# Queries and keys in device memory with their three parts adjacent, and stack loads with 16 or 48 outer rows

### What does this kernel compute?

```python
q, k, v = jnp.split(jnp.einsum('bsd,ed->bse', x, Wqkv), 3, axis=-1)   # 16 heads of 16
logits = jnp.einsum('bihd,bjhd->bhij', q, k) * scale + pos_bias[None]
attn = jax.nn.softmax(logits, axis=-1)
out = jnp.einsum('bhij,bjhd->bihd', attn, v).reshape(B, S, D)
```

### What was edited?

The part index moves from the outermost to the middle dimension of `d_q` and `d_k`, the stores follow, and a stack load walks the 16 rows of a head outermost, with its parts inside, or 48 adjacent rows where all three parts are read in order. The six groups of 16 rows of a stack then hold the same pairs in another order, the same one in queries and keys. The last line is the new load's address pattern.

```diff
-        d_q = nc.dram_tensor("d_q", (3, H * DH, TOK), BF16, kind="Internal").ap()
-        d_k = nc.dram_tensor("d_k", (3, H * DH, TOK), BF16, kind="Internal").ap()
+        d_q = nc.dram_tensor("d_q", (H * DH, 3, TOK), BF16, kind="Internal").ap()
+        d_k = nc.dram_tensor("d_k", (H * DH, 3, TOK), BF16, kind="Internal").ap()
...
-                sp.dma_start((d_q, d_k)[half][:, e * P:(e + 1) * P, n * 512:(n + 1) * 512].rearrange("r q t -> q r t"),
+                sp.dma_start((d_q, d_k)[half][e * P:(e + 1) * P, :, n * 512:(n + 1) * 512],
...
-                        v = bass.AP(tensor=src.tensor, offset=head * (DH * TOK) + (b * S + part * H * DH * TOK),
-                                    ap=[[step * H * DH * TOK, n], [TOK, DH], [1, S]])
+                        rows_ = [[TOK, n * DH]] if step and n == 3 else [[3 * TOK, DH]] + ([[step * TOK, n]] if n > 1 else [])
+                        v = bass.AP(tensor=src.tensor, offset=head * (3 * DH * TOK) + (b * S + part * TOK), ap=rows_ + [[1, S]])
```

### Where does the old version spend its time?

How to read it: one execution, slowest core, us unless ns; L and a number is a source line. 1 busy time by engine, 2 the same in 40 slices (tenths; PEclk the granted TensorE clock), 3 DMA queues, 4 the chain that set the end, 5 groups by cost and what they waited for, 6 DMA issues and landing times.

```text
span 584.4 us, 15109 instructions
## 1 busy us (share of the span) xinstructions
PE 554.0 (95%) x5555; PEld 325.4 (56%) x5556; DVE 454.3 (78%) x839; ACT 357.5 (61%) x459; POOL 271.3 (46%) x199
## 2 busy tenths in 40 slices
PE   8789998899999999999999999999999999978998
PEld 7674355344444444444444447656766678832486
DVE  3746623799999999999999995789698858378863
ACT  2644665799999999999999993222323232252200
POOL 3074662566666667666766665332533242120200
PEclk9999999899999999999999999999999999999999
DMA  9802554444444444434444400200000000000052
GB/s 236 249 16 85 190 168 166 141 150 149 146 149 146 149 147 147 146 121 128 129 135 147 145 13 3 76 1 1 0 2 1 1 0 2 2 0 1 19 155 82
DMA packets 31791, 54.67 MB, mean 94 GB/s; under 512 B 6028, under 2 KB 20700, under 8 KB 31756
## 3 DMA queue, kind: packets, MB, share of 16 engines
q1 hardware_dynamic: 29632, 53.18, 29.3%
q10 hardware_dynamic: 2124, 1.03, 0.9%
HBM read 45.45 MB, written 8.75 MB: 93 GB/s over the span
## 4 chain that ended last, share of the span: by engine, by line
PE 46%; SPq 21%; DVE 14%; issue 8%; DMA 6%; ACT 4%; POOL 1%; DVEq 0%; ACTq 0%; POOLq 0%
SPq L459 18%; PE ps L1160 8%; PE ps L1148 6%; PE ps L1012 6%; PE ps L1030 5%; PE ps L987 5%; PE ps L1216 5%; DMA side<-d_bound 3%; DVE ring L1550 2%; PE ps L873 2%; DMA xt<-in_x_dram 2%; PE ps L1077 2%; DVE ring L1365 2%; SPq L469 1%; ACT ring L800 1%
## 5 line engine op out<-in xcount | busy, mean ns | idle before, releaser
L1365 DVE TENSOR_TENSOR ring<-ps,side 128x1024 f32<-128x1024 f32 x192 | 226.5, 1218 | 29.1 <-PE ps L1012 26.0
L800 ACT ACTIVATE ring<-ring 128x1024 f32<-128x1024 f32 x192 | 192.2, 1058 | 4.5 <-DVE ring L1365 3.9
L603 POOL TENSOR_TENSOR ring<-ring,xn_f 128x1024 f32<-128x1024 f32 x64 | 153.5, 2398 | 88.7 <-ACT ring L795 88.7
L1012 PE MATMUL ps<-side 97*32 97x512 bf16 x2048 | 140.4, 382 | 8.4 <-DVE ring L1365 3.4
L1030 PE MATMUL ps<-ring,v_st 128*32 128x256 f32 x2048 | 134.0, 381 | 0.4 <-ACT ring L800 0.3
L1030 PEld LDWEIGHTS ps<-ring,v_st 128*32 128x32 f32 x2048 | 61.3, 110 | 52.7 <-ACT ring L800 1.6
L1012 PEld LDWEIGHTS ps<-side 97*32 97x32 bf16 x2048 | 47.0, 96 | 74.6 <-DVE ring L1365 15.7
L795 ACT ACTIVATE ring<-ps 128x1024 f32<-128x1024 f32 x64 | 65.0, 1016 | 3.6 <-PE ps L1012 3.6
L660 POOL TENSOR_TENSOR ring<-ring,x_s 128x1024 f32<-128x1024 f32 x16 | 30.4, 1901 | 78.6 <-DVE x_s L1433 78.6
L837 ACT ACTIVATE ring<-ring 128x1024 f32<-128x1024 f32 x16 | 16.9, 1058 | 77.0 <-DVE ring L1473 77.0
L1160 PE MATMUL ps<-xvw,ring 128*128 128x256 f32 x256 | 58.0, 380 | 0.6 <-ACT ring L708 0.6
(11 more groups left out here) (214 smaller groups left out, 633.9 us busy)
## 6 DMA issues: line engine op xcount, KB each, us to landing
side<-d_line SPq DMA_DIRECT2D x16, 832.0 KB, 11.4
xn_f<-d_eline SPq DMA_DIRECT2D x16, 576.0 KB, 12.1
d_k<-side SPq DMA_DIRECT2D x8, 384.0 KB, 2.5
d_q<-ring SPq DMA_DIRECT2D x8, 384.0 KB, 2.6
side<-d_q SPq DMA_DIRECT2D x32, 96.0 KB
side<-d_k SPq DMA_DIRECT2D x32, 96.0 KB
xt<-in_x_dram SPq DMA_DIRECT2D x4, 512.0 KB, 12.2
side<-d_q SPq DMA_DIRECT2D x32, 64.0 KB
```

Source lines behind the costliest of these rows:

```text
L603: pool.tensor_tensor(r_, r_, eslab[:, u // 2, jt * P:jt * P + S], ALU.mult).then_inc(factor_done, 1)
L800: act.activation(r_, r_, ACT.Exp).then_inc(exp_done, 1)
L1012: last = pe.matmul(ps[32 * c:32 * c + 32, 2 * slot_of[gi] + q, :], st_k[0:STACK, u, jt * P + 32 * c:jt * P + 32 * c + 32], st_q[0:STACK, u ...
L1365: dve.tensor_tensor(ring[:, g % TPB, :], ps[:, 2 * slot_of[g]:2 * slot_of[g] + 2, :].rearrange("p a b -> p (a b)"), slab[:, u // 2, at:at ...
```

### How fast was the old version?

| | before |
|---|---|
| time, median of 3 runs (lowest, highest) | 585.93 us (585.63, 587.45) |
| the profiled execution's own time | 586.13 us |
| its span in the trace | 584.4 us |
| PE / VectorE / ScalarE / GpSimd busy | 95% / 78% / 61% / 46% |
| PE's waits for a stack's last load, `side<-d_bound` (84 to 336 us) | 2.8 us, 3 waits, longest 2.0 |
| share of L459 (issue of stack loads) in the chain that ended last | 18% |

### What was expected?

The prediction took ScalarE to bound steady attention, with only the stage's start on the path. Gains of 2.0 + 0.8 + 0.4 = 3.2 us took 585.9 to 582.7 us, range 579.5 to 585.5.

### What happened to the run time?

About level: a run takes 0.48% less time than it did.

| | before | after |
|---|---|---|
| median of 11 runs each, before and after side by side | 586.78 us | 583.87 us |
| lowest and highest | 583.24 to 587.66 us | 581.36 to 585.56 us |
| ratio after to before | | 0.9952, 95% interval 0.9929 to 0.9974 |
| profiled execution, own time | 586.13 us | 582.17 us |
| its span | 584.4 us | 580.1 us |

The changed kernel is faster by 0.48%, which is 2.8 us (1.5 to 4.2 by the interval). The two profiled executions differ by more, 4.3 us: 3.71 us lie inside attention, and attention begins 0.55 us earlier, which is less than the spread of that start over all the traces of this case (95.09 to 97.93 us).

The account below looks back on a forecast made before the run.

Parts of the forecast that it names:

- slow clock: PE behind the second-stack wait: sixteen score matmuls take 1.80 us instead of 1.04, clock 0.88; estimated 0.8 us gained.
- Few engines carry these transfers: Stack loads in attention: outer count 3 or 2 uses few DMA engines; 48 or 16 outer rows should spread over all.
- The wait of 2.0 us at the second stack goes: Start of attention: PE idles 1.99 us until released at 104.59; landing earlier removes 2.0 us.
- The two later waits: Later PE waits for a stack, 0.8 us together, go; ScalarE hides perhaps half, so 0.4 us gained.
- The sync engine has hardly a pause: Attention: three key loads issue in 6.25 us, query loads in 2.17; loads run beside the work, only the start on path.
- The steady rate does not change: Steady stretch of attention: ScalarE, 190.01 of 192.00 us busy, sets the rate, so no gain there.
- The way to a slower kernel: Sync engine issue: 0.2 us more per load, some 24 loads a step; 601 us with half saved; chance of slower 0.07.

Follow-up runs that it names:

- the third profile: The kernel before, unchanged, profiled a third time; measured 584.85 us, span 583.1 us.

### Why the prediction came out near the measured time, and which steps of it failed

The main cause: a stack load with 3 or 2 as its outermost count (a narrow load) went through few DMA engines, so the second stack came late at the start of attention and PE stood 1.4 to 2.0 us; the sync engine then stayed late for the whole loop, which took 0.5 to 1.5 us longer. The change gives these loads an outermost count of 16 or 48 (wide loads). With the new load pattern alone, on the old layout, the kernel took 0.9946 of the time before (0.9924 to 0.9968); with the new layout alone 1.0001 (0.9974 to 1.0027). With wide loads for only the first four of the 32 stacks it was 0.9927 (0.9899 to 0.9955), no less a gain than that of the whole change (0.9952), so it was the late start that set the loss going.

**Forecast 582.7 us, a gain of 3.2 us; measured 583.87 us, a gain of 2.8 us (ratio 0.9952, interval 0.9929 to 0.9974).** That the sum came so near is in part luck: against the two profiles of the kernel before that have no slow clock, the start was worth about 0.7 us less than forecast, the slow clock 0.8 us less, and the loop 0.9 us more.

- *Few engines carry these transfers.* This held, as far as packets and shares can show it. Between slab loads the 16 DMA engines were one to three tenths busy before. The same 54.7 MB come with 7756 packets under 512 bytes where they had 6028, 54 more for each of 32 stacks. With 4 stacks changed the count is 6245 (217 more, 4 x 54 is 216), with 28 changed 7540 (1512 more, 28 x 54). The Trainium skill, page "DMA: Bandwidth & Descriptors", section "Why a DMA increments its semaphore by 16 and not by 1", says that a transfer is dealt to the largest number of engines, up to 16, that divides the outermost counts above 1 of both sides, and that each engine ends its share with a write of one increment to the semaphore. As an estimate by that page a tensor's three loads end with 3 + 2 + 16 such writes before and 3 x 16 after, 54 more per stack for two tensors; the trace agrees, with 1728 more over 32 stacks.

- *The wait of 2.0 us at the second stack goes.* The wait went; it was worth about 1.3 us. Two more profiles of the kernel before had waits of 1.42 and 1.80 us there, and from the first scores to the first transposes of heads they took 1.1 and 1.5 us longer than the changed kernel (10.78 and 11.18 against 9.70 us).

- *If PE's gap closes, part of the slow clock behind it goes, 0.8 us.* This step failed. In the first profile the clock behind the wait was 0.88 of 2.4 GHz between 105 and 120 us, that is, in part at 1.2 GHz, and that start took 12.95 us, about 1.6 us more than the third profile's, allowing for its wait being 0.2 us longer. But with a gap of 1.42, 1.80, 2.14 and 2.17 us at that place, four other traces (two of the kernel before, one with the new layout alone, one with narrow loads for the first four stacks alone) have 1.00 in that window. So such a gap does not by itself bring the dip, and the forecast had priced a feature of one execution.

- *The two later waits, 0.8 us together, are worth 0.4 us, as ScalarE hides half.* The share hidden was about right, the term too small. The profile that the forecast was made from lost 0.5 us there (243.48 against 243.02 us in the rest of the stage), but two more had six waits each, 2.3 and 2.2 us in sum, and lost 1.5 and 1.2 us. So the gain is about 1.3 us at the start and 1.3 us in the loop, 2.6 us in the traces without the dip, where 2.8 us were measured. Reading one execution hid that: waits of 0.2 to 0.6 us that come and go are not visible in a single profile that has only two of them.

- *The sync engine has hardly a pause, but the loads of the loop run beside the work, and only the start lies on the path.* The first part held, the second failed. The chain of work that ended last ran through the issue of stack loads for 18, 23 and 30% of the span in three profiles of the kernel before, and after the change for 0%; the 18% stood in the page that the forecast was made from. With wide loads for the first four stacks alone, and 28 of 32 still narrow, the kernel took 583.91 us (ratio 0.9927, 0.9899 to 0.9955), PE waited for no stack, the sync engine paused 56.9 us in the loop, and slab loads landed in 4.3 us, as after the change (4.4 us). With a late start the same narrow loads left it no pause, and slabs took 11.4 us. So lateness sustained itself: there is a prompt and a late course of the same loop, and with narrow loads the start decides which one runs. Wide loads get out of the late course: with narrow loads for the first four stacks alone, PE's waits ended with the one at 122.7 us. That start and loop would hang together like this was not in the forecast. Why narrow loads do not catch up was not isolated. What the traces show is that in the late course slabs are issued within 1 us behind narrow loads, and the three key loads behind the slabs hold the sync engine for some 5 to 6.5 us; in the prompt course it has paused some 4 us ahead of the slabs, and the same triple takes 2.1 to 2.2 us.

- *The steady rate does not change, because ScalarE sets it.* This held only for the one profile: 190.01 us busy of 192.00 before, 190.03 after. Two more profiles of the kernel before have 189.38 and 189.74 there, and the one with the new layout alone 187.35, so waits of the late loop did reach ScalarE. That it is nearly full all the same fits with 68.3 us of new pauses of the sync engine bringing no more than this; no run changed ScalarE's own work.

- *The way to a slower kernel, longer issue of the new patterns,* did not come: three query loads issue in 1.6 us and three key loads in 1.9 us, where a narrow triple takes 2.0 to 2.2 in the prompt course.

One thing stays open: with narrow loads for the first four stacks and wide ones in the loop, the kernel gained 0.37% (0.13 to 0.60%), while its trace lost 2.8 us in attention against the wide start, as the kernel before does. No profile of the kernel before exists from that comparison, so how much that one lost in its loop is not known. The nearest one is of the kernel with the new layout alone, whose loads have the same outermost counts and whose time was the same: it took 258.94 us in attention, 6.2 us more than with the wide start, 4.3 of them behind the first transposes. If the kernel before lost as much there, the 0.37% is no surprise; that is not shown.

### What carries over to other kernels?

Put the count that can be divided over all DMA engines outermost in a load, and read a long stretch of low DMA share with a steady low GB/s as a sign that it isn't; the layout in device memory need not change for that. Whether it costs time is another question: with wide loads for the first four stacks alone, the narrow loads behind them cost nothing that the trace shows. A share of the loader in the chain that ended last, here 18%, is a sign that its loads do not simply run beside the work. Where a loop follows a start of several loads, look at the start first: a loader that begins late can stay late with no wait of its own, as here with narrow loads, and one that begins early keeps its lead with the same loads. Small waits that vary need more than one profile before they are priced.

### What did the runs show of the hardware that was not expected?

- Loads with an outermost count of 3 or 2 held up others behind them on the same queue. At the start of attention (85 to 106 us), where the sync engine issues slabs right behind a stack in both kernels, the two 832 KB slabs, whose outermost count is 128, took 9.2 us (median) to land before the change and 4.8 us after it. In the loop it was 11.4 and 4.4 us. With wide loads for the first four stacks alone it was 4.3 us in the loop, behind narrow loads, but there the sync engine had paused some 4 us ahead of each slab.
- The granted clock of TensorE dipped in some executions and not in others, with the same instructions on TensorE. Of 11 executions of the changed kernel, those with a mean clock of 0.997 to 1.000 have spans of 579.6 to 580.7 us, and those with 0.991 to 0.992 have 582.9 to 583.8 us; one with 0.995 has 582.1. In the 33 runs of the kernel before, those with 0.997 to 1.000 spread from 583.0 to 587.7 us, so the clock is not all that varies there. A difference of 3 us is as large as the effect of this change, so a pair of single traces can show twice the gain or none.
